# Running sums of the weighted keys one step later, and the radicands' seed at the end of ScalarE's step

### What is the reference?

```python
# attn: h = layernorm(xn) * gamma + beta
keys = h @ Wk.T + bk
values = h @ Wv.T + bv
key_att = keys @ Wka.T + bka
w = exp(key_att / sqrt(256))
w = w / cumsum(w, axis=1)
pooled = cumsum(w * keys, axis=1)
attn = pooled * values
# ffn: blocks of 32 elements quantised to a 6-bit grid
ffn = dequantised(quantise(xn)) @ dequantised(quantise(Wf)).T + bf
```

### What was edited?

`pool_keys` of sequence n-1 now runs in step n. Its first half follows `sum_weights(0)`, its second half follows `attend`. `finish(0)` moves ahead of `sum_weights(0)`. On ScalarE `weight(1)` comes ahead of `log_sum(0)`, `take_keys(1)` and `log_sum(1)` come ahead of `normalise(2)`, and `guess` moves from the middle of the step to its end, ahead of `z_high`. The last of the sequences is scanned in an extra step after `finish`. What is computed stays the same.

```diff
--- before.py
+++ after.py
@@ -754,17 +754,17 @@
                     weight(0)
                     normalise(0)
                     normalise(1)
+                    weight(1)
                     log_sum(0)
-                    weight(1)
-                    guess()
                     take_keys(0)
                     share(0)
+                    take_keys(1)
+                    log_sum(1)
                     normalise(2)
-                    log_sum(1)
-                    take_keys(1)
                     share(1)
                     normalise(3)
                     take_value()
+                    guess()
                     z_high()
 
             steps(act, step)
@@ -1070,11 +1070,12 @@
                                                  ALU.mult, ALU.subtract).then_inc(diff_done, 1)
 
                 def pool_keys(h):
-                    if runs(n, 0):
-                        wait(dve, pin_done, n + 1)
+                    if runs(n, -1):
+                        j = (k - 1) % 2
+                        wait(dve, pin_done, n)
                         if h == 1:
-                            wait(dve, attn1_done, n - 1)
-                        dve.tensor_tensor_scan(pooled[:, k % 2, h], keys[:, k % 2, h], zeros, 0.0, ALU.add, ALU.add).then_inc(pooled_done, 1)
+                            wait(dve, attn1_done, n - 2)
+                        dve.tensor_tensor_scan(pooled[:, j, h], keys[:, j, h], zeros, 0.0, ALU.add, ALU.add).then_inc(pooled_done, 1)
 
                 def attend():
                     if runs(n, -1):
@@ -1181,24 +1182,24 @@
                     radicand(0)
                     radicand(1)
                     halve()
-                    pool_keys(0)
                     for s in range(5):
                         refine(s)
                     normalise()
-                    pool_keys(1)
                     block_max()
                     block_scale(0)
                     block_scale(1)
                     block_scale(2)
                 if k == 1:
                     sum_weights(0)
+                    pool_keys(0)
                     tile_stats(4)
-                    tile_stats(5)
                     sum_weights(1)
                     subtract_log(0)
+                    pool_keys(1)
+                    tile_stats(5)
+                    subtract_log(1)
                     tile_stats(6)
                     tile_mean_var(4)
-                    subtract_log(1)
                     tile_mean_var(5)
                     value_coefs()
                     attend()
@@ -1212,38 +1213,36 @@
                     radicand(1)
                     block_scale(2)
                     halve()
-                    pool_keys(0)
-                    refine(0)
-                    pool_keys(1)
-                    for s in range(1, 5):
+                    for s in range(5):
                         refine(s)
                 if 1 < k < B:
                     tile_stats()
+                    finish(0)
                     sum_weights(0)
-                    finish(0)
-                    tile_mean_var()
+                    pool_keys(0)
                     subtract_log(0)
                     sum_weights(1)
+                    finish(1)
+                    tile_mean_var()
                     radicand(0)
-                    finish(1)
+                    subtract_log(1)
                     radicand(1)
-                    subtract_log(1)
+                    attend()
                     halve()
-                    attend()
+                    pool_keys(1)
                     block_max()
                     block_scale(0)
                     refine(0)
                     block_scale(1)
                     refine(1)
                     block_scale(2)
-                    refine(2)
-                    pool_keys(0)
-                    refine(3)
-                    pool_keys(1)
-                    refine(4)
+                    for s in range(2, 5):
+                        refine(s)
                 if k >= B:
                     finish(0)
                     finish(1)
+                    pool_keys(0)
+                    pool_keys(1)
                     attend()
 
             steps(dve, step)
```

### What does the profiler show before the change?

One profiled execution on the slowest core, in us unless ns is written; L12 is line 12 of the kernel. 1 busy time (PEld: TensorE's weight loads), 2 busy tenths in 40 slices (PEclk: granted clock), 3 DMA queues, 4 the chain that ended last, 5 costly groups with the idle time before them and its releaser, 6 DMA issues.

```text
span 471.9 us, 7793 instructions
## 1 busy us (share of the span) xinstructions
PE 404.0 (86%) x2293; PEld 234.2 (50%) x2293; DVE 388.8 (82%) x803; ACT 318.6 (68%) x511; POOL 380.2 (81%) x215
## 2 busy tenths in 40 slices
PE   4666668998899879998999979997999989999996
PEld 2432335554545545554455544553555545555554
DVE  4776999896898969887998878887889978888773
ACT  2372667786677578875777777775777878888550
POOL 3476697986899868886989868888888969999941
PEclk9579689999999999999999999999999989999999
DMA  5903546687566647777466667767465565667532
GB/s 167 311 1 90 109 85 179 164 179 178 118 158 166 160 113 178 178 178 172 91 154 161 161 151 178 163 146 163 109 155 117 127 135 133 135 133 135 134 90 90
DMA packets 165396, 67.76 MB, mean 144 GB/s; under 512 B 131200, under 2 KB 165376, under 8 KB 165376
## 3 DMA queue, kind: packets, MB, share of 16 engines
q1 hardware_dynamic: 165376, 67.52, 61.3%
HBM read 18.22 MB, written 16.78 MB: 74 GB/s over the span
## 4 chain that ended last, share of the span: by engine, by line
DVE 34%; PE 19%; ACT 18%; issue 14%; POOL 9%; DVEq 3%; DMA 1%; ACTq 0%; SPq 0%; POOLq 0%
DVE bn L1003 9%; POOL keys L854 8%; ACT w L666 6%; DVE sums L1064 6%; DVE sums L1069 5%; DVE pooled L1077 4%; PE product L450 3%; PE product L449 3%; PE product L448 3%; ACT sums L661 3%; ACT w L642 3%; DVE zero_bank L1098 2%; ACT z L675 2%; ACT keys L649 2%; DVE xs L1092 2%
## 5 line engine op out<-in xcount | busy, mean ns | idle before, releaser
L448 PE MATMUL product<-z_turned,w_hi 128*128 128x512 f16 x320 | 123.8, 387 | 22.9 <-ACT keys L649 22.7
L449 PE MATMUL product<-z_turned,w_hi 128*128 128x512 f16 x320 | 124.0, 387 | 0.0
L450 PE MATMUL product<-z_turned,w_lo 128*128 128x512 f16 x320 | 123.6, 386 | 0.0
L854 POOL TENSOR_TENSOR keys<-keys,w 128x1024 f32<-128x1024 f32 x32 | 75.6, 2362 | 54.2 <-ACT w L666 54.0
L661 ACT ACTIVATE sums<-sums 128x512 f32<-128x512 f32 x64 | 40.0, 624 | 72.8 <-DVE sums L1064 72.8
L1077 DVE TENSOR_TENSOR_SCAN pooled<-keys,zero_bank 128x512 f32<-128x512 f32 x64 | 75.3, 1208 | 11.4 <-POOL keys L854 9.3
L1064 DVE TENSOR_TENSOR_SCAN sums<-w,zero_bank 128x512 f32<-128x512 f32 x64 | 77.8, 1216 | 5.8 <-DVE bn L1003 4.3
L675 ACT ACTIVATE z<-xs,z_bias,rs 128x256 f32 (+1 forms) x120 | 67.5, 589 | 5.3 <-DVE z_bias L1051 5.3
L466 PE MATMUL result_bank<-w_hi,d_turned 128*128 128x256 f16 x256 | 71.0, 277 | 0.0
L467 PE MATMUL result_bank<-w_hi,d_turned 128*128 128x256 f16 x256 | 70.8, 277 | 0.0
L468 PE MATMUL result_bank<-w_lo,d_turned 128*128 128x256 f16 x256 | 70.6, 276 | 0.0
(11 more groups left out here) (109 smaller groups left out, 667.3 us busy)
## 6 DMA issues: line engine op xcount, KB each, us to landing
xs<-in_L_attn_hidden_states SPq DMA_DIRECT2D x32, 512.0 KB, 4.8
result<-xs SPq DMA_DIRECT2D x31, 512.0 KB, 4.9
d_turned<-d_parts SPq DMA_TRANSPOSE x32, 4.7
result<-xs SPq DMA_DIRECT2D x2, 256.0 KB, 2.6
z_turned<-z_parts SPq DMA_TRANSPOSE x30, 4.4
wka_nat<-in_L_attn_Wka SPq DMA_DIRECT2D x1, 256.0 KB, 2.9
w_nat<-in_L_attn_Wk SPq DMA_DIRECT2D x1, 256.0 KB, 3.5
w_nat<-in_L_ffn_weight SPq DMA_DIRECT2D x1, 256.0 KB, 5.5
```

What stands on the lines that cost most here:

```text
L448: pe.matmul(bank[:], w_hi[m][:, f, rows], turned[:, 0, :, f], start=(f == 0), stop=False)
L449: pe.matmul(bank[:], w_hi[m][:, f, rows], turned[:, 1, :, f], start=False, stop=False)
L450: last = pe.matmul(bank[:], w_lo[m][:, f, rows], turned[:, 0, :, f], start=False, stop=(f == H - 1))
L854: pool.tensor_tensor(keys[:, i], keys[:, i], w[:, i], ALU.mult).then_inc(pin_done, 1)
```

### How long did it take before?

| what | value |
|---|---|
| median of three runs | 473.46 us (473.22 to 473.9) |
| the profiled execution's own time | 473.65 us |
| span of the profile | 471.9 us |
| PE / DVE / ACT / POOL busy | 404.0 / 388.8 / 318.6 / 380.2 us |
| mean granted TensorE clock | 0.96 |
| `weigh_keys`, POOL L854, mean of one | 2362 ns |
| `pool_keys`, DVE L1077, mean of one | 1208 ns |
| `sum_weights`, DVE L1064, mean of one | 1216 ns |
| `subtract_log`, DVE L1069, mean of one | 737 ns |
| `log_sum`, ACT L661, mean of one | 624 ns |
| `weight`, ACT L642, mean of one | 767 ns |
| `take_keys`, ACT L649, mean of one | 766 ns |

### What was expected?

A loop of dependent work over GpSimd's weighing was taken to bound the kernel. Six turns of 4.4 us give about 26 us, less a fifth: 473.5 - 21 = 452 us, range 444 to 464 us.

### What happened to the run time?

Run time went down by 6.5%.

The changed kernel took 442.84 us (median of four runs, 441.93 to 443.04) beside 473.44 us for the kernel before on the same chip: a ratio of 0.9349, 95% interval 0.9333 to 0.9365, so 30.6 us faster.

A forecast was written before the change was run, and what follows sets the result against it.

The forecast's parts named there:

- The loop over the weighing: GpSimd's weighing, both scans on VectorE and the next running sum form a dependent loop; ordinary step 12.80 us, falling by 0.7 us.
- What is left of the loop: Weighing, GpSimd's attend, TensorE's turning back, finish(0) at 254.5 us, then some 7.7 us to the next weighing: 12.1 us a step.
- The seed in the middle of the step: ScalarE's seed waits 2.20 us, VectorE's subtraction 2.85 us; moved to the end, group step falls from 15.80 to some 13.5 us.
- a turn's gain: Four steps, one with a group, give 3 x 0.7 + 2.3 = 4.4 us; six turns about 26 us.
- the deduction: A fifth taken off the gain for order effects, since three engines are near full: 473.5 - 21 = 452 us.
- The last steps: Steps at the kernel's end give nothing, because TensorE already leads the chain of waits there.
- The way to the other side: finish(0) first makes the new loop exceed 12.80 us, late seed delays normalising; 0.2 us more in 32 steps: 480 us; slower 0.07.

### Why the prediction named the causes, and why its sum was too small

The change made the kernel 30.6 us faster, 473.44 to 442.84 us, through two moves. With these two alone, VectorE's scans of the weighted keys one step later and ScalarE's seed for the reciprocal roots at the end of its step, the kernel took 442.99 us. Each carries about half: the seed's move alone gave 458.05 us beside 474.27 us, 16 us, and the scans' move on top of it the other 15 us. With only the scans put back in the changed kernel it took 464.23 us, 21 us more; some 6 us of this are the other reorderings, which cost time while the scans stand at their old place and none once they are moved.

**The loop over the weighing: right.** The forecast said that GpSimd's weighing, both scans ahead of the next step on VectorE, the running sum, the logarithm and the shares form a loop that sets the ordinary step, 12.80 us, above any engine's own work. With the scans out of it, that step fell to 11.85 us; with the scans alone put back it was 12.88 us.

**What is left of the loop: a loop sets the step, as forecast, but its way and its length were not those.** The forecast let the loop run on over GpSimd's attend, TensorE's turning back, `finish(0)` and the running sum, 12.1 us a step. The trace has the weighing to `finish(0)` at 4.41 us (forecast 4.43) and from there to the next weighing at 7.44 us (forecast 7.7), together 11.85 us. But behind the turning back the longer way was another: over the second score on TensorE and its exponential on ScalarE, `weight(1)`, which the change had put ahead of `log_sum(0)`. With ScalarE's order put back, `log_sum(0)` came 0.5 us sooner behind the start of the running sum, and an ordinary step took 11.79 us, a late one 11.65 us. So the way over `finish(0)` is no longer than that, and not 12.1 us; that the changed kernel's 11.85 us came near the forecast is in part luck.

That a loop and not an engine sets the changed kernel's step was tested: with eight matmuls, 0.8 us of TensorE's time, left out of every step, TensorE waited 0.82 us for GpSimd's attend ahead of its turning back, the step stayed at 11.84 us and the kernel took 443.57 us. TensorE's own need is at most 11.65 us a step, as the late steps with ScalarE's old order have all matmuls in.

The Trainium skill says on this, in "Perfetto Trace Analysis", section "Identifying the Most-Contended Engine", that the share of time in which matmuls are busy is not a good measure of the distance to the limit. The trace agrees: TensorE shows 11.80 busy of 11.80 us in a late step of the changed kernel, and the step did not shorten when a part of the matmuls was taken out.

**The seed in the middle of the step: right in kind, too small in size.** ScalarE waited for the radicands with the keys and shares behind it, and VectorE's subtraction then waited for ScalarE. The forecast left about 1.4 us of extra time to a step with a group for small operations on VectorE. With the seed's move alone the step with a group fell from 15.45 us to 12.75 us, the length of its neighbours. In the changed kernel, where VectorE is fuller, a group costs 0.35 us in its own step and 0.70 us in the next, 1.05 us in all. Put back into the middle, the seed cost 3.2 us in each step with a group, and the kernel took 461.82 us.

**The steps that failed** are the size of a turn's gain and the deduction. The forecast had 4.4 us for a turn of four steps; it was 5.7 us (54.15 to 48.43 us). Of these 1.3 us, about 1.0 us is the loop, four steps of 0.25 us, and the rest is the group. Over six turns the gain was set nearly 8 us too low. The words "I take off a fifth of it for order effects, since three engines are near full" took off another 5 us. In the turns hardly any such effect shows: VectorE's busy share rose from 82% to 89% and GpSimd's from 81% to 87%, ScalarE's new order costs 0.15 us a turn (48.43 us, and 48.28 us without it), and the turns still gave more than the forecast. There were losses, but at the ends. The step from the second weighing to the third, while the pipeline fills, became 1.9 us longer (15.17 to 17.02 us); with the scans and the first steps as before it took 15.47 us, and which part of their new order costs it is open. The six steps behind the last group lost 1.3 us. All in all the gain is some 3.5 us short of six turns of 5.7 us, so the deduction was about 2 us too large and its reason not the one that the trace shows. Together that makes the 9 us.

**The last steps: nearly right.** They were to give nothing, and went from 11.70 to 11.85 us: ScalarE's new order, with `weight(1)` ahead of `log_sum(0)`, is in the loop there, and without it they took 11.65 us and the kernel 440.67 us. The forecast's reason was that TensorE leads the chain of waits in them. The run with fewer matmuls shows that such a chain does not prove it: the chain put 49% on TensorE in the changed kernel and 9% without those matmuls, at the same step length.

**The way to the other side: did not happen.** `finish(0)` ahead of the running sum was to make the new loop longer than 12.80 us; the loop has 11.85 us, and a kernel with `finish(0)` behind the running sum had nearly the same turn, 48.5 us beside 48.4 us. Nor did the late seed hold up the step behind the group: with the seed's move alone that step took 13.15 us, and 13.14 us before.

### What carries over to other kernels?

When four engines are each 70 to 85% busy and none is full, follow one item of data around until it comes back to the engine from which it started, and add up the distances from start to start: that sum is the step, and an operation that the next item need not wait for can be taken out of it by one step of delay. Where two ways lead to the same operation, look which of them ends last; here it was not the one that had been summed. A small operation whose operands come late stood best at the end of an in-order list, because in the middle everything behind it waited as long as it did. Count the first and the last steps of a pipeline by themselves: a share taken off the gain of the repeating steps has no wait to stand on.

### What did the runs show of the hardware?

In the first 70 us, while the pipeline fills, the granted clock is below 1.00 in several stretches before the change, after it and in the run without eight matmuls a step. In that run it fell once more, from 1.00 to 0.50, that is from 2.4 to 1.2 GHz, after TensorE had stood idle for 2.77 us ahead of its turning back. In the changed kernel TensorE was idle for 1.90 us at the same place, and the granted clock stayed at 1.00. From the windows of the run without the eight matmuls:

```profile
80.00:82.00 2.00, 1.41 (x10) 1.18 (x11) 1.59 (x5) 1.34 (x3) 2.00 (x2) 0.90 0.08 24
82.00:84.00 2.00, 2.00 (x7) 0.65 (x5) 2.00 (x3) 0.00 (x0) 2.00 (x2) 0.50 0.09 19
84.00:86.00 2.00, 2.00 (x9) 0.81 (x8) 0.72 (x2) 1.32 (x3) 2.00 (x2) 0.75 1.13 212
```

The step with it took 13.38 us, the same step of the changed kernel 11.83 us. So about 1.5 us of that run's time are this; by this estimate it would stand at 442.0 us without it (443.57 - 1.55), still within 1 us of the changed kernel. One 128x512 matmul at 82.68 us took 0.63 us, and 0.38 us from 85.13 us on. TensorE is named busy for all of 82 to 84 us: the busy share alone does not show the lower clock.
